# Attention tower on one core: where the values are spread and how the query and key norms are rooted

### What does this kernel compute?

```python
def _rms_norm(x, w):
    ms = jnp.mean(jnp.square(x), axis=-1, keepdims=True)
    return x * jax.lax.rsqrt(ms + EPS) * w
...
c_q = jnp.einsum('bhtd,ld->bhtl', xh, W_DQ)
q_c = jnp.einsum('bhtl,dl->bhtd', c_q, W_UQ)
q_c_norm = _rms_norm(q_c, q_norm_w)
...
k_c, v_c = (kv[..., :HD], kv[..., HD:])
k_c_norm = _rms_norm(k_c, k_norm_w)
...
attn = jax.nn.softmax(scores + causal, axis=-1)
ctx = jnp.einsum('bhqk,bhkd->bhqd', attn, v_c)
```

### What does the change do?

Stage 2 of POOL no longer spreads the values; ScalarE does, in stage 4, with four Copy activations scaled by the mask. The sums of squares get the epsilon from VectorE (a new short instruction), POOL raises them to the power -0.5 in one instruction of 32 columns, and the root on ScalarE and the reciprocal on VectorE go away. The query and key norms so wait for POOL. A semaphore tells ScalarE that POOL has cleared vs and filled its column of ones.

```diff
@@ ScalarE, step
+                elif s == 4:
+                    act.wait_ge(vt_ready, g + 1)
+                    if g == 0:
+                        act.wait_ge(ones_ready, 1)
+                    for n in range(4):
+                        r = act.activation(vs[:, gg, :, :, :, n, 0:HD].rearrange("p c j h d -> p (c j h) d"),
+                                           tbuf[:, gg, :, :].rearrange("p c (x d) -> p (c x) d", d=HD), ACT.Copy,
+                                           scale=kp("quad")[:, n:n + 1])
+                    r.then_inc(v_ready, 1)
@@ ScalarE, finish
-                if s == 2:
-                    act.wait_ge(ssq_ready, g + 1)
-                    if g == 0:
-                        act.wait_ge(ld_keep, 16)
-                    act.activation(rinv[:, gg, :], ssq[:, gg, :], ACT.Sqrt, bias=kp("eps")).then_inc(rms_ready, 1)
-                elif s == 4:
+                if s == 4:
                     act.wait_ge(s_ready, g + 1)
                     act.activation(kbuf[:, gg, :], kbuf[:, gg, :], ACT.Exp).then_inc(p_ready, 1)
@@ POOL, step
                 elif s == 2:
-                    pool.wait_ge(vt_ready, g + 1)
-                    for n in range(4):
-                        r = pool.tensor_scalar(vs[:, gg, :, :, :, n, 0:HD].rearrange("p c j h d -> p (c j h) d"),
-                                               tbuf[:, gg, :, :].rearrange("p c (x d) -> p (c x) d", d=HD),
-                                               kp("quad")[:, n:n + 1], None, ALU.mult)
-                    r.then_inc(v_ready, 1)
-
+                    pool.wait_ge(ssq_ready, g + 1)
+                    pool.tensor_tensor(rinv[:, g % 4, :], ssq[:, g % 4, :], kp("power").to_broadcast([P, 2 * H]),
+                                       ALU.pow).then_inc(rms_ready, 1)
@@ VectorE, norm_qk
                 dve.wait_ge(rms_ready, g + 1)
-                link(dve.reciprocal(rinv[:, gg, :], rinv[:, gg, :]))
@@ VectorE, step
                 elif s == 2:
                     dve.wait_ge(sq_ready, g + 1)
-                    dve.tensor_reduce(ssq[:, gg, :], nk[:, gg, :, :].rearrange("p a (h d) -> p (a h) d", d=HD),
-                                      AXX, ALU.add).then_inc(ssq_ready, 1)
+                    link(dve.tensor_reduce(ssq[:, gg, :], nk[:, gg, :, :].rearrange("p a (h d) -> p (a h) d", d=HD),
+                                           AXX, ALU.add))
+                    dve.tensor_scalar(ssq[:, gg, :], ssq[:, gg, :], HD * RMS_EPS, None, ALU.add).then_inc(ssq_ready, 1)
                     dve.transpose(tbuf[:, gg, :, :], proj_banks(g)[:, :, 3 * P:4 * P]).then_inc(vt_ready, 1)
```

More of the change, by code:

```diff
@@ L121 @@
 for _n, _w in (("pos", 256), ("wq", 256), ("wu", 256), ("b1", 32), ("bu", 1), ("ident", 128),
-               ("block", HC), ("par", 2), ("quad", 4), ("causal", T), ("eps", 1), ("power", 1), ("mod", 4)):
+               ("block", HC), ("par", 2), ("quad", 4), ("causal", T), ("power", 1), ("mod", 4)):
     KEEP[_n] = (_at, _at + _w)
@@ L222, in build @@
         st_out = sem("st_out")
-        setup_pe, setup_u, setup_done = sem("setup_pe"), sem("setup_u"), sem("setup_done")
+        setup_pe, setup_u, setup_done, ones_ready = sem("setup_pe"), sem("setup_u"), sem("setup_done"), sem("ones_ready")
         patch_done, hnt_done, proj_done, qkt_done = sem("patch_done"), sem("hnt_done"), sem("proj_done"), sem("qkt_done")
@@ L584, in _ @@
                     held = None
-                if kind == "att" and a in (2, 4):
+                if kind == "att" and a == 4:
                     held = (a, b)
@@ L633, in _ @@
             pool.wait_ge(ld_keep, 16)
-            link(pool.tensor_copy(vs[:, :, :, :, :, :, HD].rearrange("p g c j i h -> p (g c j i) h"),
-                                  kp("quad").unsqueeze(1).to_broadcast([P, 4 * NC_ * GI, 4])))
+            pool.tensor_copy(vs[:, :, :, :, :, :, HD].rearrange("p g c j i h -> p (g c j i) h"),
+                             kp("quad").unsqueeze(1).to_broadcast([P, 4 * NC_ * GI, 4])).then_inc(ones_ready, 1)
             for at, (kind, a, b) in enumerate(ORDER):
@@ L889 @@
     put(setup, SETUP, "bias", rows(a["L0_tok_b"]))
-    keep[:, KEEP["eps"][0]] = HD * RMS_EPS
     keep[:, KEEP["power"][0]] = -0.5
```

### What did one profiled run look like?

How to read it: one execution, slowest core, us unless ns; L and a number is a source line. 1 busy time by engine, 2 the same in 40 slices (tenths; PEclk the granted TensorE clock), 3 DMA queues, 4 the chain that set the end, 5 groups by cost and what they waited for, 6 DMA issues and landing times.

```text
span 292.4 us, 5117 instructions
## 1 busy us (share of the span) xinstructions
PE 256.5 (88%) x2016; PEld 223.9 (77%) x2016; DVE 180.6 (62%) x421; ACT 143.9 (49%) x283; POOL 98.1 (34%) x94
## 2 busy tenths in 40 slices
PE   3858673599768999997989999999999999999996
PEld 2647442378657899886866898898899899899896
DVE  0252674957697796589997669583483593442551
ACT  1112554621552784737678715924955932912920
POOL 5342899932020550037395010070086070000000
PEclk9897959569999999999999999999999999999999
DMA  7924415006200000003221000031036002000001
GB/s 238 375 92 129 157 38 180 0 4 222 103 2 0 1 2 2 0 2 99 84 62 49 0 2 0 2 111 35 0 104 186 0 0 74 0 0 2 0 20 54
DMA packets 11655, 17.79 MB, mean 61 GB/s; under 512 B 1008, under 2 KB 7280, under 8 KB 11632
## 3 DMA queue, kind: packets, MB, share of 16 engines
q1 hardware_dynamic: 11632, 17.47, 18.5%
HBM read 16.42 MB, written 1.05 MB: 60 GB/s over the span
## 4 chain that ended last, share of the span: by engine, by line
PE 64%; DVE 18%; ACT 5%; POOL 5%; DMA 4%; issue 2%; SPq 1%; ACTq 0%
PE psum L348 63%; DMA hid<-setup 3%; POOL vs L616 3%; DVE hid_l L796 2%; DVE nk L686 2%; ACT hid L571 1%; DVE bnst L679 1%; ACT hid_h L570 1%; POOL rstd L624 1%; DMA raw<-w 1%; DVE ssq L723 1%; POOL w2l L630 1%; DVE nk L710 1%; DVE acc L749 1%; DVE nk L747 1%
## 5 line engine op out<-in xcount | busy, mean ns | idle before, releaser
L348 PE MATMUL psum<-w2h,hid_h 128*128 128x256 f32 x256 | 73.6, 288 | 0.0
L570 ACT ACTIVATE hid_h<-psum,keep_sb 128x512 fp32r<-128x512 f32 (+1 forms) x80 | 48.6, 607 | 50.9 <-PE psum L348 43.3
L348 PE MATMUL psum<-w2l,hid_h 128*128 128x256 f32 x256 | 72.4, 283 | 0.0
L348 PE MATMUL psum<-w2h,hid_l 128*128 128x256 f32 x256 | 72.4, 283 | 0.0
L796 DVE TENSOR_TENSOR hid_l<-hid,hid_h 128x512 fp32r<-128x512 f32 (+1 forms) x80 | 49.0, 625 | 37.1 <-ACT hid L571 37.0
L348 PE MATMUL psum<-x2t_h,w1h 128*128 128x512 f32 (+1 forms) x160 | 58.0, 362 | 4.7 <-ACT hid L571 2.9
L348 PE MATMUL psum<-x2t_l,w1h 128*128 128x512 f32 (+1 forms) x160 | 55.5, 347 | 0.0
L348 PE MATMUL psum<-x2t_h,w1l 128*128 128x512 f32 (+1 forms) x160 | 55.4, 346 | 0.0
L348 PEld LDWEIGHTS psum<-w2h,hid_h 128*128 128x128 f32 x256 | 49.0, 191 | 0.7
L348 PEld LDWEIGHTS psum<-w2l,hid_h 128*128 128x128 f32 x256 | 49.1, 192 | 0.2
L348 PEld LDWEIGHTS psum<-w2h,hid_l 128*128 128x128 f32 x256 | 49.0, 191 | 0.0
(11 more groups left out here) (81 smaller groups left out, 280.4 us busy)
## 6 DMA issues: line engine op xcount, KB each, us to landing
raw<-w SPq DMA_DIRECT2D x40, 256.0 KB, 2.9
xt<-x_t SPq DMA_DIRECT2D x8, 384.0 KB, 3.1
out<-acc SPq DMA_DIRECT2D x8, 128.0 KB, 1.7
wtok_sb<-wtok_t SPq DMA_DIRECT2D x2, 384.0 KB, 4.7
acc<-setup SPq DMA_DIRECT2D x1, 512.0 KB, 6.7
b_sb<-b_rows SPq DMA_DIRECT2D x1, 512.0 KB, 5.5
keep_sb<-keep SPq DMA_DIRECT2D x1, 482.5 KB, 6.5
hid<-setup SPq DMA_DIRECT2D x1, 320.0 KB, 7.4
```

What stands on the lines that cost most here:

```text
L348: return pe.matmul(o, a, b, start=first, stop=last, skip_group_check=not group)
L570: act.activation(hid_h[:, fc, 0:width], ps, ACT.Relu, bias=b1)
```

### How long did it take before?

| | before |
|---|---|
| time, median of 3 runs (lowest to highest) | 293.95 us (292.68 to 294.87) |
| profiled execution: its own time, span of the trace | 294.33 us, 292.4 us |
| mean granted clock of TensorE | 0.953 of full speed |
| busy: TensorE, VectorE, ScalarE, POOL | 256.5, 180.6, 143.9, 98.1 us |
| TensorE busy from 30 to 60 us (granted clock) | 17.24 of 30 us (0.72) |
| TensorE busy from 90 to 165 us (granted clock) | 70.59 of 75 us (1.00) |
| TensorE busy from 165 to 200 us | 35.00 of 35 us |

### Faster or slower?

Slower: a run takes 11.0% more time than it did.

The kernel after takes 325.52 us (median of 4 runs, 325.06 to 327.73), beside 294.41 us for the kernel before (now the median of 4 runs). The ratio is 1.1097, with a 95% interval of 1.1043 to 1.1151: slower by 11%.

A forecast was written before the change was run, and what follows sets the result against it. From 30 to 60 us a chain through the engines other than TensorE was taken to bound the kernel; squares 4 to 4.5 us earlier, later effects about cancelling, gave 293.95 - 4 = 290 us (predicted 290.0, range 286.8 to 304).

The forecast's parts named there:

- if most is start-up, the power takes about 1 us: On POOL, between sum of squares and norms: 32 columns take about 1 us if little of one column's 550-670 ns repeats.
- gain gone at about 3 us: On POOL: a power of about 3 us would stand where the root and the waits stood, leaving no gain.
- The strongest way to the other side: On POOL: at 150 ns or more a column the power takes 5 us, norms wait, kernel ends near 302 us.
- the squares of the third and fourth group: On ScalarE: these come 4 to 4.5 us earlier, and TensorE, unbroken from 58 to 75 us, carries this on.
- behind 90 us table loads saved and copies added on ScalarE about cancel: On ScalarE after 90 us: saved table loads about offset the added spreading copies, some 1.6 us a group.
- the root's way over ScalarE with its table loads: On the chain from 30 to 60 us: the change removes the square root and the 1.28 us table load before it.
- VectorE's swap: On VectorE: a reciprocal is exchanged for an equally short addition.
- behind the attention nothing moved: From 165 us on: TensorE has no gap, so nothing more is to be had.

### Why was the prediction wrong?

The main cause of the 31 us is the length of the power itself: 5.47 us for 32 columns, eight times, between the sums of squares and the norms that TensorE's next transposes need. With the power alone exchanged for a multiplication of the same operands (239 ns; the root is left out by this) the kernel took 291.06 us instead of 325.52. The eight instructions are 41.8 us shorter by that (43.7 less 1.9 us busy), and 34.5 us of it arrive at the end.

- The step that failed is the length put on the power: "if most is start-up, the power takes about 1 us". It measured 5.47 us. The trace of before had powers of one column only, 550 ns undisturbed and 670 ns in the mean; the prediction left open how much of that repeats with the columns, then took a cheap case as the likeliest. With 16 columns the power takes 2.95 us and with 32 columns 5.47 us, 0.16 us for each further column. By these widths most of the one-column time is indeed start-up, about 0.4 of 0.55 us (an estimate), but the rest comes 31 times more. For 1 us in all, a further column would have had to cost less than 15 ns (0.45 us over 31 columns), and no row spoke for that. A fill of one column on POOL took 98 ns in the same profile; with the other 450 ns of the one-column power as the price of a column, 32 columns would have been 14 us. The centre of 1 us stood at the edge of that span.
- The forecast set the norms' new wait against the root and the waits that it replaced: gain gone at about 3 us, whole at 1 us. That was too cheap as well. With the power on half the columns (2.95 us, and 0.22 us for a multiplication of the rest) the kernel took 308.76 us in one run, 14 us more than before. Between that run and the one with the multiplication alone lie 17.7 us for 2.92 us of POOL time in each group, 6.1 us for each microsecond. An estimate on this line, rough because TensorE also stood 1.0 us for an input load in the run with half the columns, puts the break-even at 0.9 us, the power of about three columns, and the kernel with a power of 1 us at some 295.7 us.
- The strongest way to the other side was named with nearly the right price (150 ns a column, 5 us) and the wrong end, 302 us, for which the prediction gives no sum. The spreading that the power replaced on POOL had stood on the chain only for the first two groups (3.72 and 3.64 us), by way of the weight buffer, while the power is waited for directly, in all eight groups: VectorE stood 34.3 us in total at it. The second four groups, which run beside the feed-forward products, lost about 19 of the 32 us that the attention grew by: VectorE works in order, and while it waits for a power it also makes no low parts for the feed-forward layers.
- The rest of the forecast was nearly right, its parts less so. With the multiplication in the power's place, 291.06 us stand beside the forecast 290, and the attention ended 3.8 us earlier. But the squares of the third and fourth group came 2.9 and 2.7 us earlier and not 4 to 4.5, because they need the projections as well: in the kernel before these had ended at 43.8 and 45.5 us, 2.8 and 2.6 us ahead of the squares, so the weights could give back hardly more than that. The missing microsecond came behind the squares, which the prediction did not foresee; that the sum fits is in part luck.
- That gain needed both halves of the change. With the values on ScalarE and nothing else changed the third group's squares came 1.0 us earlier and the fourth's no earlier, since the projections themselves came later: POOL's subtractions now fell on VectorE's multiplication of the keys (0.98 and 1.14 us in place of 0.42 and 0.56), and the projections took 6.13 us in place of 4.89 at a lower granted clock (0.59 in place of 0.74). That kernel took 297.93 us, slower by 0.7 to 1.7%.
- That "behind 90 us table loads saved and copies added on ScalarE about cancel" held. From the seventh group's squares to the end of the attention the kernel before took 31.7 us, the one with the copies and the multiplication, without root and table loads, 32.0 us, and the one with the copies, the root and its table loads 35.1 us. There ScalarE feeds TensorE with the feed-forward activations, and two sets of copies of 1.60 us stood on the chain in both, so the copies are not free; the loads saved pay for them.
- What held besides: the root's way over ScalarE with its table loads and the reciprocal was worth removing. With the values on ScalarE in both, the kernel with a short POOL instruction in place of root and reciprocal took 291.06 us and the one with them 297.93 us. VectorE's swap was a little better than even (the addition 186 ns, the reciprocal 342 ns). And behind the attention nothing moved: 115.2 us to the end before and after.
- The multiplication of 16 and 32 columns took 215 and 239 ns, 1.5 ns for each further column, and a subtraction of 512 columns 1.36 us, 2.7 ns a column with its start; the power is some hundred times dearer by the column than the multiplication. The Trainium skill, page "GPSIMD Engine Reference", section "Performance versus the Vector engine", puts elementwise work of two inputs on this engine at about 2.6 cycles an element. That is an estimated 2.2 ns at the 1.2 GHz that the same page gives for this engine in its section "Specifications". The subtraction of this trace lies near it and the multiplication below it; for a power that section gives no price.

### What carries over to other kernels?

The time of an instruction on one column does not give the time on many, not even when most of it is start-up: what is left repeats with every column. Where the trace has only one width, work out what the rest may cost at the full width, or run a second width, before counting on start-up, above all for a function such as a power. When an instruction is exchanged for another on a different engine, count who waits for the new result directly and how often, not how much busier the engine gets. And when a wait names one engine, look for what would have ended just behind it: taking the named wait away is worth only the distance to the second one.

### What was not expected of the hardware?

A power on POOL costs about 0.16 us for each further column of 128 partitions, evenly between the three widths measured (1, 16 and 32 columns), against 1.5 ns for a multiplication.

The multiplication of keys by weights on VectorE, which reads two tiles from SBUF, takes either 414 or about 800 ns in the kernel after. The trace of that line (count, then minimum, median and maximum in ns, first and last start):

```profile
L709 DVE TENSOR_TENSOR nk<-nk,keep_sb x8: 414/802/808, 38.0 to 180.6; 128x256 f32<-128x256 f32 x8
```

One of its slow places in the timeline of VectorE, and what POOL does then in its own:

```profile
44.75 0.81 DVE L709 TENSOR_TENSOR nk<-nk,keep_sb 128x256 f32<-128x256 f32 x1
```

```profile
44.02 1.26 POOL L630 TENSOR_TENSOR w2l<-raw,w2h 128x512 fp32r<-128x512 f32 x1
```

In all five slow cases POOL is in its subtraction of two SBUF tiles when the multiplication starts; in the three fast ones POOL is idle. VectorE's multiplication does not run at half speed, it waits: here POOL's subtraction ends at 45.28 us and the multiplication at 45.56 us, and in all five cases it ends 0.27 to 0.29 us behind the subtraction. In the kernel with only the values moved it started earlier within a subtraction and took up to 1.21 us, and ended 0.28 us behind it again. So the cost is what is left of POOL's subtraction, about 0.4 us each time in the kernel after. Beside the spreading instructions of POOL, which read one tile, the same multiplication took 0.42 and 0.56 us in the kernel before. The Trainium skill, page "GPSIMD Engine Reference", section "Specifications", says that POOL shares its SBUF interfaces with VectorE and that instructions of VectorE with two SBUF inputs contend there; this trace agrees, with 0.81 us in place of 0.41.
